# One transfer instead of two for the weights of a routed expert tile

### What does this kernel compute?

```python
# layer 2: E = 9, TOP_K = 2, H, I = 256, 704
logits = jnp.einsum('bsh,he->bse', x, Wr)
topk_w, topk_idx = jax.lax.top_k(softmax(logits), TOP_K)       # topk_w is then normalised, cw scatters it
gate = jax.nn.silu(jnp.einsum('th,ehi->tei', xf, Wg))
hidden = gate * jnp.einsum('th,ehi->tei', xf, Wu)
out = jnp.einsum('tei,eih,te->th', hidden, Wd, cw)
# layer 3: E = 8, the expert is argmax(router_logits)
ye = jnp.einsum('sbi,hi->sbh', silu(g) * u, down_w[e])
out = out + jnp.where(mask, ye, 0.0)
```

### Which lines change?

The weights of an expert lie in one array, per partition 2816 values of gate and up and behind them 1536 of down, and in one buffer of the same layout; `gu` and `wd` are views of it. There is one transfer per tile, with one semaphore per buffer. It is issued when the down matmuls of the tile that held the buffer are done, and TensorE waits for it once, ahead of the tile's first duo. There are still four buffers, and their total size is the same.

```diff
-        gu = [st.sb(f"gu{j}", [P, KD, GU]) for j in range(NW)]
-        wd = [st.sb(f"wd{j}", [P, NC, D]) for j in range(NW)]
+        both = [st.sb(f"expert{j}", [P, KD * GU + NC * D]) for j in range(NW)]
+        gu = [t[:, 0:KD * GU].rearrange("p (k u) -> p k u", k=KD) for t in both]
+        wd = [t[:, KD * GU:KD * GU + NC * D].rearrange("p (c d) -> p c d", c=NC) for t in both]
...
-        gu_loaded, wd_loaded = [st.event() for _ in range(NW)], [st.event() for _ in range(NW)]
+        loaded = [st.event() for _ in range(NW)]
...
                     if t >= NW:
-                        sp.wait_ge(duo_psum.sem, 3 * (t - NW + 1))
-                    sp.dma_start(gu[t % NW][:, :, :], io[gu_name][bass.ds(e, 1)]).then_inc(gu_loaded[t % NW].sem, 16)
-                    if t >= NW:
                         sp.wait_ge(down_done.sem, t - NW + 1)
-                    sp.dma_start(wd[t % NW][:, :, :], io[down_name][bass.ds(e, 1)]).then_inc(wd_loaded[t % NW].sem, 16)
+                    sp.dma_start(both[t % NW][:, :], io[expert_name][bass.ds(e, 1)]).then_inc(loaded[t % NW].sem, 16)
...
                 for t in range(TN):
-                    pe.wait_ge(gu_loaded[t % NW].sem, 16 * (t // NW + 1))
+                    pe.wait_ge(loaded[t % NW].sem, 16 * (t // NW + 1))
                     pe.wait_ge(xt_ready.sem, t + 1)
...
                     if t + 1 < TN:
                         turn(t + 1)
-                    pe.wait_ge(wd_loaded[t % NW].sem, 16 * (t // NW + 1))
                     if t >= 2:
                         pe.wait_ge(y_ready.sem, t - 1)
...
-        return both.reshape(E, KD, P, GU).transpose(0, 2, 1, 3), rows.transpose(0, 2, 1, 3)
-
-    a["gu2"], a["down2"] = experts(f["L2_ffn_Wg"], f["L2_ffn_Wu"], f["L2_ffn_Wd"])
...
+        return np.concatenate([both.reshape(E, KD, P, GU).transpose(0, 2, 1, 3).reshape(E, P, KD * GU),
+                               rows.transpose(0, 2, 1, 3).reshape(E, P, NC * D)], axis=2)
+
+    a["experts2"] = experts(f["L2_ffn_Wg"], f["L2_ffn_Wu"], f["L2_ffn_Wd"])
```

More of the change, by code:

```diff
@@ L2110, in tile_count, with routed_ffn @@
     return E + (top * T - 1) // TS
-def routed_ffn(core, io, E, top, router, gu_name, down_name, rows_dram, table, soft):
+def routed_ffn(core, io, E, top, router, expert_name, rows_dram, table, soft):
     X, N, NT, ps = core.X, core.N, core.NT, core.ps
@@ L2497, in routed_ffn_2 @@
 def routed_ffn_2(core, io):
-    routed_ffn(core, io, 9, 2, "Wr2", "gu2", "down2", core.rows_dram[0], core.tables[0],
+    routed_ffn(core, io, 9, 2, "Wr2", "experts2", core.rows_dram[0], core.tables[0],
                core.soft_events[0])
 def routed_ffn_3(core, io):
-    routed_ffn(core, io, 8, 1, "Wr3", "gu3", "down3", core.rows_dram[1], core.tables[1],
+    routed_ffn(core, io, 8, 1, "Wr3", "experts3", core.rows_dram[1], core.tables[1],
                core.soft_events[1])
@@ L2642, in experts @@
         rows[:, 5, 64:] = down[:, H:]
-        return both.reshape(E, KD, P, GU).transpose(0, 2, 1, 3), rows.transpose(0, 2, 1, 3)
-    a["gu2"], a["down2"] = experts(f["L2_ffn_Wg"], f["L2_ffn_Wu"], f["L2_ffn_Wd"])
-    a["gu3"], a["down3"] = experts(f["L3_ffn_gate_w"].transpose(0, 2, 1), f["L3_ffn_up_w"].transpose(0, 2, 1),
+        return np.concatenate([both.reshape(E, KD, P, GU).transpose(0, 2, 1, 3).reshape(E, P, KD * GU),
+                               rows.transpose(0, 2, 1, 3).reshape(E, P, NC * D)], axis=2)
+    a["experts2"] = experts(f["L2_ffn_Wg"], f["L2_ffn_Wu"], f["L2_ffn_Wd"])
+    a["experts3"] = experts(f["L3_ffn_gate_w"].transpose(0, 2, 1), f["L3_ffn_up_w"].transpose(0, 2, 1),
                                    f["L3_ffn_down_w"].transpose(0, 2, 1))
```

### What did one profiled run look like?

The page is one execution under the profiler, slowest core; times in us unless marked ns, Lnnn a source line. Parts: engine busy times, 40 slices in busy tenths (PEclk is TensorE's granted clock), DMA queues, the critical chain, the costliest instruction groups (busy, mean ns, idle before and its releaser), DMA issues. The chain is left out here.

```text
span 1336.0 us, 22823 instructions
## 1 busy us (share of the span) xinstructions
PE 1138.5 (85%) x8403; PEld 820.3 (61%) x8403; DVE 633.3 (47%) x1892; ACT 472.6 (35%) x1339; POOL 237.5 (18%) x297
## 2 busy tenths in 40 slices
PE   5989898999999999862776799956999948976998
PEld 3877344555555555542444577746999935655997
DVE  3532661445544555457887488843222242332222
ACT  1211002344335443422554489921222214631221
POOL 2133123000000000005111122111222224311222
PEclk9988899999999999865999799967999976987999
DMA  8423000000000000000000333246989610029992
GB/s 244 121 116 117 0 1 22 12 13 12 12 1 12 12 1 0 1 4 19 24 23 23 92 78 78 62 148 265 329 313 320 211 62 1 2 69 360 330 330 65
DMA packets 30943, 130.43 MB, mean 98 GB/s; under 512 B 5585, under 2 KB 10841, under 8 KB 25265
## 3 DMA queue, kind: packets, MB, share of 16 engines
q1 hardware_dynamic: 27026, 117.96, 25.7%
q0 software_dynamic: 3808, 11.01, 2.9%
HBM read 121.91 MB, written 7.05 MB: 97 GB/s over the span
## 5 line engine op out<-in xcount | busy, mean ns | idle before, releaser
L2286 PEld LDWEIGHTS psum<-XT,gu 128*128 128x128 f32 x1540 | 180.5, 195 | 3.5 <-issue 1.9
L2286 PE MATMUL psum<-XT,gu 128*128 128x128 f32 x1540 | 180.9, 278 | 1.1 <-ACT XT L2474 1.1
L1232 ACT ACTIVATE A<-psum,neg_max 100x361 f32<-100x361 f32 x128 | 72.0, 563 | 193.5 <-DVE neg_max L1151 193.5
L2441 DVE TENSOR_TENSOR H<-G,psum 128x256 f32<-128x256 f32 x70 | 29.5, 421 | 185.9 <-ACT G L2486 185.9
L2321 PE MATMUL psum<-wd,H 128*128 128x256 f32 x420 | 96.5, 380 | 0.0
L1144 DVE COPY V<-psum 121x512 f32<-121x512 f32 x48 | 33.2, 692 | 125.4 <-PE psum L1057 125.4
L199 POOL TENSOR_TENSOR norm_rstd<-norm_mv,minus_half 100x1 f32<-100x1 f32 x56 | 32.3, 576 | 336.7 <-DVE norm_mv L192 333.6
L1057 PE MATMUL psum<-Wv,ctT 128*121 128x512 f32 x192 | 90.3, 597 | 0.0
L2486 ACT ACTIVATE G<-psum 128x256 f32<-128x256 f32 x70 | 26.8, 383 | 177.4 <-PE psum L2286 177.4
L1049 PE MATMUL psum<-ctT,Wk 128*128 128x361 f32 x256 | 88.6, 473 | 0.0
L1078 PEld LDWEIGHTS psum<-ident,A 100*121 100x121 f32 x384 | 58.0, 198 | 49.4 <-DVE A L1160 28.0
(11 more groups left out here) (343 smaller groups left out, 2124.2 us busy)
## 6 DMA issues: line engine op xcount, KB each, us to landing
gu<-in_gu SPq DMA_DIRECT2D x35, 1408.0 KB, 8.8
wd<-in_down SPq DMA_DIRECT2D x35, 768.0 KB, 7.5
ctT<-in_ctT SPq DMA_DIRECT2D x32, 363.0 KB, 3.1
V<-in_ctv SPq DMA_DIRECT2D x8, 726.0 KB
ctk<-in_ctk SPq DMA_DIRECT2D x8, 363.0 KB
We<-in_We SPq DMA_DIRECT2D x1, 2048.0 KB
w<-in_w SPq DMA_DIRECT2D x2, 1024.0 KB, 13.1
rows_dram<-N SPq DMA_DIRECT2D x2, 800.0 KB
```

Of the source, the lines that this page charges most:

```text
L1232: act.activation(A[n % 4][:, 0:KV], ps[n % 4][0:S, 0:KV], ACT.Exp, bias=neg_max[:, n % 4:n % 4 + 1], accum_out=total[:, n % 4:n % 4 + 1]). ...
L2286: ins = pe.matmul(out, weights[:, k, :], XT[t % 2][:, k, :], start=k == 0, stop=k == KD - 1)
```

### How long did it take before?

| what | value |
|---|---|
| time, median of 3 runs | 1343.99 us (1336.91 to 1353.29) |
| time of the profiled execution | 1337.78 us |
| its span | 1336.0 us |
| mean granted TensorE clock | 0.914 |
| TensorE matmul busy | 1138.5 us, 85% of the span |
| VectorE, ScalarE, GpSimd busy | 47%, 35%, 18% |
| 987 to 1027 us (layer 2 tiles): TensorE busy, DMA share, rate | 40.00 of 40 us, 0.89, 320 GB/s |
| 1245 to 1275 us (layer 3 tiles): TensorE busy, DMA share, rate | 29.57 of 30 us, 0.92, 324 GB/s |

### Did it help?

Change in run time: -0.44%.

| | before | after |
|---|---|---|
| median | 1344.11 us (20 runs) | 1337.54 us (20 runs) |
| ratio to before, 95% interval | | 0.9956 [0.9939, 0.9974] |
| span of the profiled execution | 1336.0 us | 1334.7 us |
| mean granted TensorE clock | 0.914 | 0.912 |

A forecast was written before the change was run, and what follows sets the result against it. The prediction took TensorE to set the pace at 7.72 us a tile, with only the gather of token rows able to move the end. It summed 1344 - 2 (saved issues and checks) + 5 (slower gathers) to 1347 us, range 1331 to 1369.

The forecast's parts named there:

- TensorE sets the pace, a tile costs 7.72 us, and only the gather can move the end: Two routed feed-forward stages, 35 tiles: TensorE paces at 0.22 + 2.59 + 4.91 = 7.72 us a tile, never waiting for weights.
- The gather is at its limit, with about 8 us for it: Last stage: a gather on the chain takes 8.52 us, against about 8 us left by two tiles of 7.72 us.
- Asking for gate and up 2.8 us later costs nothing by itself: Weight request after the down matmuls: lands 10 to 13 us after issue, well ahead, as four buffers give 23 us.
- Longer runs make a gather grow by half a microsecond, some ten times: 5 us lost: Gathers beside weight runs of 17 KB instead of 11 and 6 KB: half a microsecond over some ten gathers, 5 us.
- the sum: The prediction's addition for the whole kernel: 1344 - 2 + 5, about 1347 us.
- 35 issues and semaphore checks less, under 2 us: Routed stages: 35 issues saved on the idle sync queue and 35 semaphore checks on TensorE, under 2 us.
- The way to the other side: a quieter moment lets the gather fall towards 5.90 us, ending near 1335 us: Strongest faster case: joined request lets gathers fall towards 5.90 us, returning short gather waits and saved checks; near 1335 us.
- the short waits for rows that had been listed: TensorE's waits for gathered token rows: 9.2 us in six places, 7.0 us of it in one.

### Why was the prediction wrong?

The forecast was 1347 us, a little slower; measured were 1337.54 us against 1344.11, a little faster. The main cause of the gain: asking for the gate and up weights 2.8 us later moved the weight traffic against the gathers. Gathers of token rows fell from a median of 7.8 to 5.1 us, TensorE no longer waited for them inside a stage, and all tiles behind the first of a stage came 7.72 us apart. From the second tile to the last of both stages, 31 spacings of tiles in all, that is 245.75 - 239.38 = 6.4 us, against 5.9 us by the ratio of the runs (0.9956). With the later request alone and two transfers as before, the 31 spacings took 239.37 us too.

- *TensorE sets the pace, a tile costs 7.72 us, and only the gather can move the end.* Right. The changed kernel keeps 7.72 us, and no wait for weights appears.
- *The gather is at its limit, with about 8 us for it.* Right. In the changed kernel the transpose that uses a gather comes 7.8 us after its issue (1249.35 to 1257.17 us in layer 3; 990.03 to 997.87 us in layer 2). Before, gathers took a median of 7.8 us and on the chain of the last stage 8.09 to 8.76 us, so they pushed the tile back by some tenths; now a median gather has 2.7 us to spare.
- *Asking for gate and up 2.8 us later costs nothing by itself.* Right as to starving TensorE: asked for 4.9 us later still, the weights were never waited for. But it was set down as neutral, and it is where the whole gain lies, as the kernel with the late request alone shows.
- *Longer runs make a gather grow by half a microsecond, some ten times: 5 us lost.* This is the step that failed, in its sign: gathers shrank by 2.7 us in the median, and 6.4 us were gained. Length and moment were weighed together, with the moment left out of the sum. The times of issue in the trace before pointed to it: a gather went out 0.45 us ahead of a gate and up request, and a weight request now comes 2.8 us later in the tile. The gather then falls in the end of one transfer and goes ahead of the next. A loss by joining shows only with the request at the old point of a tile: there gathers took 8.4 us and the time was 1.0172 of before.
- *35 issues and semaphore checks less, under 2 us.* Nothing of it is seen: the kernel with two transfers, which keeps them all, has the same spacings (239.37 us against 239.38). The times of whole runs are too scattered to exclude a microsecond or two.
- *The way to the other side: a quieter moment lets the gather fall towards 5.90 us, ending near 1335 us.* That is what happened, at 1337.54 us. It stood beside the sum and should have been the sum. Its price is another matter: the short waits for rows that had been listed, 9.2 - 7.0 = 2.2 us, and the checks, under 2, come to some 4 us and not to the 9 that lead to 1335. Late gathers cost 6.4 us in all; the list began at 950 us and left out the waits of TensorE's operand loads.

That late gathers were what lengthened the spacings is shown from the other side as well: with a fourth row buffer and the weights as before, gathers still took 7.2 us, but the spacings were 7.72 us and the time 0.9968 of before.

The Trainium skill, page "DMA: Bandwidth & Descriptors", section "Queues, rings and completion order", says that each DMA engine takes turns between its queues, a packet of several descriptors at a time. The packet records agree in kind: before, from 993 to 996 us, 70 gate-up packets start and not one row packet, though a gather with little beside it lands 2.8 us after its issue, and this one was issued at 992.19 us; from 996 to 997 us 25 gate-up and 23 row packets start. How many packets of weights go before rows have a turn on one engine stays open, because the records do not tell the engines apart.

### What carries over to other kernels?

When two streams share the DMA engines and one of them is short and waited for, look at when each is issued within the period: moving the bulk request by a few microseconds, so that the short transfer comes up as the bulk one ends, was worth all of a 0.4% gain here, and joining the bulk transfers showed none. A gather whose landing time equals the time it is given is a limit of its own, even where the engine it feeds is over 98% busy; one more row buffer removed it here with the bulk requests left where they were. So before joining transfers, ask what their new moment collides with.

### What was not expected of the hardware?

Rows of an indirect transfer did not at first take turns one for one with the weight packets: in the tile before that was counted, 70 weight packets of the running transfer started from 993 to 996 us and no row packet of the gather, and then 25 and 23 in one microsecond. After, with a quiet stretch of little over 1 us between two weight transfers, the 64 row packets of a store and a gather went through in it (27 from 992 to 993 us, 37 from 993 to 994 us). The longer packets that were feared did no harm there: gathers took 5.1 us with joined transfers and 4.8 us with two, at the same spacing of tiles. That this is because rows and weights hardly met fits these counts but was not shown by itself.
